# Local attention scores issued alternately for two row halves, with one scaled exponential for each of sixteen heads

**Trace summary.** How to read it: one execution, slowest core, us unless ns; L and a number is a source line. 1 busy time by engine, 2 the same in 40 slices (tenths; PEclk the granted TensorE clock), 3 DMA queues, 4 the chain that set the end, 5 groups by cost and what they waited for, 6 DMA issues and landing times.

```text
span 4240.9 us, 143942 instructions
## 1 busy us (share of the span) xinstructions
PE 3920.6 (92%) x51008; PEld 3164.1 (75%) x51008; DVE 3437.1 (81%) x5289; ACT 2941.3 (69%) x7610; POOL 2726.8 (64%) x3451
## 2 busy tenths in 40 slices
PE   5999799995999999999999999999999999999996
PEld 5888688884777777777777777777777777777775
DVE  7999544445989888898898988989889898898984
ACT  5888577774777767777676776767767777677774
POOL 3333223225877777777777777777777777777772
PEclk9999899997999999999999999999999999999998
DMA  2000000000121111211112111121111211111111
GB/s 81 0 0 0 5 0 0 0 0 23 37 56 34 34 39 31 56 33 31 39 33 53 34 30 39 31 56 32 32 39 31 56 33 31 39 31 37 34 30 44
DMA packets 128483, 131.86 MB, mean 31 GB/s; under 512 B 72001, under 2 KB 81474, under 8 KB 127170
## 3 DMA queue, kind: packets, MB, share of 16 engines
q1 hardware_dynamic: 128066, 126.27, 12.4%
HBM read 23.46 MB, written 2.10 MB: 6 GB/s over the span
## 4 chain that ended last, share of the span: by engine, by line
PE 56%; issue 14%; POOL 12%; DVE 10%; ACT 5%; SPq 1%; POOLq 1%; DMA 1%; DVEq 0%; ACTq 0%
PE bank L1651 6%; PE bank L1699 6%; PE bank L1427 5%; PE bank L1688 5%; PE bank L1429 4%; PE bank L1428 4%; PE bank L1672 4%; PE bank L1496 3%; POOL rsb L627 3%; PE bank L1474 3%; PE bank L1748 3%; DVE n2c L1236 2%; PE bank L1508 2%; DVE rs L1257 2%; PE bank L1534 2%
## 5 line engine op out<-in xcount | busy, mean ns | idle before, releaser
L596 POOL TENSOR_TENSOR rsb<-tu 128x512 f32<-128x512 f32 x768 | 993.1, 1303 | 411.5 <-PE bank L1651 400.7
L1222 DVE TENSOR_TENSOR tu<-bank,tabs 128x1024 f32<-128x1024 f32 x768 | 933.7, 1216 | 231.9 <-POOL rsb L596 101.1
L558 POOL TENSOR_TENSOR P<-P,ri 128x512 f32<-128x512 f32 x256 | 266.6, 1041 | 589.5 <-DVE ri L1129 589.5
L1651 PE MATMUL bank<-ident,rsb 128*128 128x128 f32 x3072 | 497.4, 285 | 116.7 <-POOL rsb L627 105.0
L627 POOL TENSOR_TENSOR rsb<-rsb,rn 128x512 f32<-128x512 f32 x576 | 594.7, 1047 | 1.8 <-issue 1.6
L1427 PE MATMUL bank<-W_high,yTh 128*128 128x512 f32 x1152 | 556.0, 483 | 29.3 <-DVE gT L1322 18.7
L919 ACT ACTIVATE P<-bank,nb,rn 128x64 f32<-128x64 f32 x1536 | 497.3, 413 | 68.9 <-POOL nb L618 60.9
L1651 PEld LDWEIGHTS bank<-ident,rsb 128*128 128x128 f32 x3072 | 343.3, 142 | 195.0 <-issue 104.4
L1428 PE MATMUL bank<-W_low,yTh 128*128 128x512 f32 x1152 | 464.2, 403 | 0.0
L1429 PE MATMUL bank<-W_high,yTl 128*128 128x512 f32 x1152 | 463.7, 402 | 0.0
L1672 PEld LDWEIGHTS bank<-KT,QP 64*32 64x32 f32 x24576 | 362.9, 107 | 87.9 <-issue 87.9
(11 more groups left out here) (138 smaller groups left out, 9024.4 us busy)
## 6 DMA issues: line engine op xcount, KB each, us to landing
QP<-PTs SPq DMA_DIRECT2D x672, 64.0 KB, 2.0
V<-PTs SPq DMA_DIRECT2D x672, 64.0 KB, 2.0
W<-attn_w_dram SPq DMA_DIRECT2D x5, 1536.0 KB, 6.8
xs<-XB SPq DMA_DIRECT2D x48, 128.0 KB
xs<-XB SPq DMA_DIRECT2D x48, 127.0 KB
W<-attn_w_dram SPq DMA_DIRECT2D x5, 512.0 KB, 3.8
F<-up_w_dram SPq DMA_DIRECT2D x6, 384.0 KB, 7.1
XA<-x_dram SPq DMA_DIRECT2D x4, 512.0 KB, 6.2
```

What stands on the lines that cost most here:

```text
L596: pool.tensor_tensor(r, t[:, 0], t[:, 1, :, ::-1, :], ALU.add).then_inc(C.rsum.sem, 1)
L1222: dve.tensor_tensor(t, ps, tb, ALU.mult).then_inc(C.rotated.sem, 1)
L1651: t = pe.transpose(TRPS[i % 2][:, j * T:(j + 1) * T], rsb[:, o:o + 128], ident[:, :])
```

**Starting point.**

| what | value |
|---|---|
| time, median of 3 runs | 4231.08 us (4228.43 to 4234.46) |
| profiled execution, own time | 4242.73 us, span 4240.9 us |
| granted TensorE clock, mean | 0.971 |
| busy: PE, PEld | 3920.6 us (92%), 3164.1 us (75%) |
| busy: DVE | 3437.1 us (81%) |
| busy: ACT | 2941.3 us (69%) |
| busy: POOL | 2726.8 us (64%) |
| chain that ended last, by engine | PE 56%, issue 14%, POOL 12%, DVE 10%, ACT 5% |

**Reference program.**

```python
def attn_layer(x, Wqkv, qs, ksc, Wo):          # 16 heads of 64, windows of 32
    q, k, v = split_heads(x @ Wqkv)
    q = l2norm(q) * qs
    k = l2norm(k) * ksc
    q = q * cos * scale + rotate_half(q) * sin * scale
    k = k * cos * inv + rotate_half(k) * sin * inv
    sim = einsum('bhwie,bhwje->bhwij', windows(q), previous_and_own_window(k)) * 8
    attn = softmax(where(mask, -max, sim))
    return merge_heads(einsum('bhwij,bhwje->bhwie', attn, previous_and_own_window(v))) @ Wo

def ffn_layer(x, g, bln, W1, b1, W2, b2):
    a, gate = split(layernorm(x) * g + bln) @ W1 + b1
    return a * gelu(gate) @ W2 + b2

for i in range(6):
    x = attn_layer(shift_tokens(x), ...) + x
    x = ffn_layer(shift_tokens(x), ...) + x
```

**Patch.**

- The two score groups of a unit become one; its small matmuls alternate between rows 0 to 63 (even heads, one bank) and rows 64 to 127 (odd heads, the other bank). The group starts when both banks are free.
- All sixteen heads take an exponential of their own, with the reciprocal norm as scale and the scaled maximum as bias. The subtraction on VectorE (`below`), the batched exponential (`exps_rest`) and the normalising of q's second chunk go.
- Transposes 0 and 1 (q) wait only for the rotated sum; 2 and 3 (k) for the normalised chunk.
- The feed-forward products use other banks: the gates a projection bank and the two banks of transposes and of x, the linear halves the projection banks and a transpose bank. The turns of every engine are put in a new order.

```diff
-        GATES = [SPS[0], SPS[1], YPS]
-        LINEARS = [PROJ[0], PROJ[1], TRP]
+        GATES = [PROJ[0], TRP, YPS]
+        LINEARS = [PROJ[1], PTP, PROJ[0]]
...
                 def bias(w, r):
...
-                    q = rn[:, p * 2 * H:p * 2 * H + 8].rearrange("t (c r) -> t r c", r=2)[:, r]
-                    pool.tensor_tensor(nb[:, r * 8:r * 8 + 4], mx[:, r * 8:r * 8 + 4], q, ALU.mult)\
+                    q = rn[:, p * 2 * H:p * 2 * H + 16].rearrange("t (c r) -> t r c", r=2)[:, r]
+                    pool.tensor_tensor(nb[:, r * 8:r * 8 + 8], mx[:, r * 8:r * 8 + 8], q, ALU.mult)\
                         .then_inc(C.bias.sem, 1)
...
                 def exps_heads(w, r):
...
-                    act.wait_ge(C.below.sem, C.below.of(n, r + 1))
                     act.wait_ge(C.probT.sem, C.probT.before(n, 1, 2))
                     pv = PL[p].rearrange("t (b h k) -> t h b k", b=2, h=H)
-                    for c in range(4):
+                    for c in range(8):
                         h, k = 2 * c + r, p * 2 * H + 2 * c + r
                         e = act.activation(pv[:, h], SPS[r][:, c * 2 * WIN:(c + 1) * 2 * WIN].rearrange("t (b k) -> t b k", b=2),
                                            ACT.Exp, bias=nb[:, r * 8 + c:r * 8 + c + 1], scale=rn[:, k:k + 1])
                     e.then_inc(C.prob.sem, 1)
-
-                def exps_rest(w):
-                    n, p = w.n, w.p
-                    act.wait_ge(C.below.sem, C.below.of(n, 2))
-                    pv = PL[p].rearrange("t (b k) -> t b k", b=2)[:, :, 8 * WIN:16 * WIN]
-                    act.activation(pv, pv, ACT.Exp).then_inc(C.prob.sem, 1)
...
-                def below(w, r):
-                    n, p = w.n, w.p
-                    dve.wait_ge(C.rowmax.sem, C.rowmax.of(n, r + 1))
-                    pv = PL[p].rearrange("t (b c r k) -> t c r b k", b=2, c=8, r=2)[:, 4:8, r]
-                    dve.tensor_tensor(pv, SPS[r][:, BANK // 2:BANK].rearrange("t (c b k) -> t c b k", c=4, b=2),
-                                      mx[:, r * 8 + 4:(r + 1) * 8].unsqueeze(2).unsqueeze(3).to_broadcast([T, 4, 2, WIN]),
-                                      ALU.add).then_inc(C.below.sem, 1)
...
-                    if i:
-                        pe.wait_ge(C.normed.sem, C.normed.of(n, i))
+                    if i >= 2:
+                        pe.wait_ge(C.normed.sem, C.normed.of(n, i - 1))
                     else:
-                        pe.wait_ge(C.rsum.sem, C.rsum.of(n, 1))
+                        pe.wait_ge(C.rsum.sem, C.rsum.of(n, i + 1))
...
-                def scores(w, r, freed=None):
-                    n, p = w.n, w.p
-                    if freed:
-                        pe.wait_ge(freed.sem, freed.value)
+                def scores(w, *freed):
+                    n, p = w.n, w.p
+                    for f in freed:
+                        if f:
+                            pe.wait_ge(f.sem, f.value)
                     pe.wait_ge(C.qk_sb.sem, C.qk_sb.of(n, 4))
 
-                    pe.wait_ge(C.below.sem, C.below.before(n, r + 1))
-                    pe.wait_ge(C.prob.sem, C.prob.before(n, r + 1))
-                    bank, half = SPS[r], slice(64 * r, 64 * (r + 1))
-                    pe.matmul(bank[:, :].rearrange("t (c k) -> t c k", c=8), identb[:, :],
-                              masks[:, T:T + 2 * WIN].unsqueeze(1).to_broadcast([128, 8, 2 * WIN]),
-                              start=True, stop=False)
+                    pe.wait_ge(C.prob.sem, C.prob.before(n, 2))
+                    for r in range(2):
+                        pe.matmul(SPS[r][:, :].rearrange("t (c k) -> t c k", c=8), identb[:, :],
+                                  masks[:, T:T + 2 * WIN].unsqueeze(1).to_broadcast([128, 8, 2 * WIN]),
+                                  start=True, stop=False)
                     for c in range(8):
                         for b in range(T // WIN):
                             first = 0 if b else WIN
-                            q = QT[p][half, c * T + b * WIN:c * T + (b + 1) * WIN]
                             k0 = (p * 8 + c) * T
-                            k = KT[half, k0 + b * WIN - WIN + first:k0 + (b + 1) * WIN]
-                            mm = pe.matmul(bank[b * WIN:(b + 1) * WIN, c * 2 * WIN + first:(c + 1) * 2 * WIN], q, k,
-                                           start=False, stop=c == 7)
-                    mm.then_inc(C.scores.sem, 1)
+                            for r in range(2):
+                                half = slice(64 * r, 64 * (r + 1))
+                                q = QT[p][half, c * T + b * WIN:c * T + (b + 1) * WIN]
+                                k = KT[half, k0 + b * WIN - WIN + first:k0 + (b + 1) * WIN]
+                                mm = pe.matmul(SPS[r][b * WIN:(b + 1) * WIN, c * 2 * WIN + first:(c + 1) * 2 * WIN], q, k,
+                                               start=False, stop=c == 7)
+                    mm.then_inc(C.scores.sem, 2)
...
                 def turns(t):
-                    t.unit(transpose_qk, -2, 2)
                     t.unit(project, -1, 3)
                     t.unit(transpose_x, 0)
+                    t.unit(transpose_qk, -2, 2)
+                    t.unit(transpose_qk, -2, 3)
                     t.unit(project_v, -2, 0)
                     t.unit(weigh_v, -4, 0)
-                    t.unit(transpose_qk, -2, 3)
                     t.unit(project_v, -2, 1)
+                    t.unit(transpose_qk, -1, 0)
                     t.unit(weigh_v, -4, 1)
-                    t.unit(scores, -2, 0)
-                    t.unit(transpose_qk, -1, 0)
+                    t.unit(scores, -2)
                     t.unit(project, 0, 0)
                     t.unit(project, 0, 1)
-                    t.unit(scores, -2, 1)
-                    t.unit(transpose_qk, -1, 1)
-                    t.unit(project, 0, 2)
                     t.unit(project_out, -4)
-                    t.unit(transpose_qk, -1, 2)
-                    t.unit(project, 0, 3)
-                    t.block(down, -4, t.held_by(CL.qk_sb, -1, 2))
-                    t.block(up_gate, -3, 0, t.held_by(CL.prob, -2, 1))
-                    t.unit(transpose_x, 1)
-                    t.unit(project_v, -1, 0)
+                    t.block(up_gate, -3, 0, t.held_by(CL.rotated, 0, 1), t.filled_by(CF.gate, -4, 3))
+                    t.block(up_linear, -3, 0, t.held_by(CL.rotated, 0, 2), t.filled_by(CF.gate, -4, 1))
+                    t.block(up_gate, -3, 1, t.held_by(CL.qk_sb, -1, 1), t.filled_by(CF.gelu, -4, 2))
+                    t.block(up_linear, -3, 1, t.held_by(CL.qk_sb, -2, 4), t.filled_by(CF.upd, -4, 1))
+                    t.block(up_gate, -3, 2, t.held_by(CL.yT_low, 0, 1), t.filled_by(CF.xnT, -3, 1))
+                    t.unit(project, 0, 2, t.used_by(CF.gelu, -3, 1, 0))
+                    t.unit(project, 0, 3, t.used_by(CF.gate, -3, 1, 0))
+                    t.unit(transpose_qk, -1, 1, t.used_by(CF.gate, -3, 2, 0))
                     t.unit(weigh_v, -3, 0)
...
```

More of the change, by code:

```diff
@@ L712, in turns @@
                     t.unit(bias, 0, 1)
+                    t.unit(stage, 3)
                     t.unit(unit_length, 1, 3)
-                    t.unit(stage, 3)
                     t.unit(rotate_sum, 2, 1)
@@ L720, in turns @@
                     t.unit(bias, 1, 0)
[L721 to L725, removed]
                 all_layers(pool, turns)
@@ L976, in turns @@
                     t.unit(square, -1, 3)
+                    t.unit(exps_heads, -3, 1)
                     t.refill(split_high, 3)
-                    t.unit(exps_rest, -3)
+                    t.unit(store_trans, -2, 2)
                     t.unit(store_o, -4, 0)
-                    t.unit(store_trans, -2, 2)
                     t.unit(store_trans, -2, 3)
+                    t.unit(store_trans, -1, 0)
+                    t.unit(root, -1)
                     t.unit(evac_x, 0)
@@ L984, in turns @@
                     t.unit(store_v, -2, 1)
-                    t.unit(root, -1)
                     t.unit(store_o, -4, 1)
@@ L1007, in turns @@
                     t.table()
+                    t.unit(square, 0, 2)
+                    t.unit(store_trans, -1, 1)
+                    t.unit(square, 0, 3)
+                    t.unit(store_o, -3, 0)
+                    t.unit(exps_heads, -2, 1)
+                    t.unit(store_trans, -1, 2)
+                    t.unit(store_trans, -1, 3)
+                    t.unit(store_trans, 0, 0)
+                    t.unit(evac_x, 1)
+                    t.unit(store_o, -3, 1)
+                    t.unit(store_v, -1, 0)
+                    t.unit(store_v, -1, 1)
+                    t.refill(split_high, 4)
+                    t.refill(split_high, 5)
                     t.unit(root, 0)
-                    t.unit(store_o, -3, 1)
                     t.unit(square, 1, 0)
@@ L1331, in turns @@
                 def turns(t):
+                    t.unit(rotate, -1, 1)
```

(112 more changed lines are left out.)

144 lines of the change are left out of this document (57 added, 87 removed).

**After the run.** Run time went down by 2.8%.

| | before | after |
|---|---|---|
| time, median | 4230.76 us | 4109.3 us (4108.1 to 4122.5) |
| ratio, 95% interval | | 0.9719 (0.9698 to 0.974) |
| profiled execution, span | 4240.9 us | 4107.8 us |
| busy over the span: PE | 3920.6 us | 3771.3 us |
| busy over the span: DVE, ACT, POOL | 3437.1, 2941.3, 2726.8 us | 3131.0, 3240.6, 2568.1 us |

The account below looks back on a forecast made before the run. The prediction took TensorE to set the pace in the six layers, busy 477 of 500 us; 115 us from shorter score records and about 45 us of recovered transpose waits made -160 us: 4070 us, range 3980 to 4190.

Parts of the forecast that it names:

- main cause: Score matmuls on TensorE: alternating records between the array's two row halves lets them overlap, shortening the stream that sets the pace.
- the larger: Small score records on TensorE: 0.6 us saved per unit of 2.05 us, 115 us over 192 units.
- the smaller: Transposes 0 and 1 no longer wait for a normalised chunk: a third to half of transpose waits recovered, about 45 us.
- ScalarE's eight further exponentials: On ScalarE: about 2 us more per unit against 4.8 us free, so off the path in sum.
- The forecast way to a slower kernel: Score and projection banks: 1.5 us more wait per unit and no overlap of halves give about 4475 us; slower 0.14.

**Why the prediction was right, and what it missed.**

The prediction was 4070 us, 160 us less; measured were 4109 us, 121 us less. It named the right main cause; of its two terms, the larger came near its size partly by luck, and the smaller mostly failed.

- **Main cause: the score group is shorter on TensorE, the engine that sets the pace.** From the first mask of a unit's scores to the next work it takes 1.93 us, before 2.70 us. With the scores put back into two groups and all else of the change kept, the kernel took 4211.7 us, so in the new order of turns this is worth 102 of the 121 us. Two things make it up. Issuing the small matmuls alternately for the two row halves is worth 64 us (4173.7 us with the halves in turn inside one group): the records follow each other at 11 ns instead of 14. As the halves write to different PSUM banks, the bank alternates too, and whether rows or banks matter was not separated. Having one run of records behind both masks, instead of mask, records, mask, records, is worth another 38 us.
- **The size of this term** was said to be 0.6 us per unit for the records and 115 us in all. The group lost 0.77 us per unit, 148 us over 192 units, and 102 us of that arrived. Nearly all of the rest went into idle time: from two groups to alternation, all else equal, TensorE is busy for 144 us less in the layers and idle for 42 us more. Its waits in 2600 us of the layers are 96.5 us with two groups, 118.2 with the halves in turn, 127.9 with alternation: the faster the group, the more often the next work is not ready. That 115 us came near 102 was partly luck: alternation alone shortened the records by 0.41 us per unit, not 0.6; the single run behind both masks gave another 0.36 us, which the prediction had left out; and it took all of the saved time as arriving.
- **The step that missed: 45 us recovered because the transposes of q no longer wait.** Those waits did go: the transposes waited 87.1 us for the normalising product in 2600 us of the layers, and 2.1 after. But TensorE's waits together stayed (126.5 and 127.9 us): projections now wait for VectorE's rotations, 65.3 us. All of the change other than the score group is worth about 17 us, not 45, and a part of that can be the higher granted clock (about 0.978 with two groups in the new order, 0.973 before). The prediction took a removed wait for recovered time without asking which wait comes next.
- **ScalarE's eight further exponentials are off the path in the new order**, as predicted. Its busy share rises from 70 to 84% in the layers; with half of the exponentials left out the kernel took 4110.1 us, the same. The prediction argued this from ScalarE's free time alone; in the old order, with about as much of it free, the sixteen exponentials made VectorE's rotations wait 237.4 us for ScalarE's squares of k (46.3 us before).
- **The forecast way to a slower kernel** (both banks free together, feed-forward products in the projection banks) did not come in the new order, but slower kernels lay close. Alternation alone in the old order of turns took 4346 us (+2.8%), the sixteen exponentials alone 4255 us (+0.7%), and both together there, with alternation in three units of four, 4362 us (+3.3%). The prediction treated the new order of turns as a neutral carrier. It is not: putting the output projection back behind the third projection in two of four units, and nothing else, took the new kernel from 4109 to 4293 us (of the 177 us between the two profiled executions, 138 are idle time of TensorE and 40 longer busy time, at a granted clock of 0.967 beside 0.977). After a score group VectorE takes the maxima first and the rotation that frees the projection bank later; 1.8 us of output projection in between hide that. Moving the output projection ahead in the old order, with both parts, gave 15 us (4362 to 4347), so other turns are needed too; which of them was not separated.

The Trainium skill bears on the first point: its page "TensorEngine Tiling (Array Packing)", section Key Properties, says that different tiles of the array can load weights and multiply in parallel, and that changing the tiling mode drains the engine. The first agrees with the 14 and 11 ns above, with the open point of the banks. The second fits the two masks issued together, since that group changes between full-array and small matmuls less often and is 0.36 us shorter (2.70 to 2.34 us); no run here separates a drain from the shorter run-in of one sequence of records.

**What to carry to other kernels.**

Small matmuls that use half of the array's rows are worth trying alternately in the two halves, and masks or other full-array matmuls together ahead of them (64 and 38 us here, once the order of turns fitted); read the gain from start to start of the neighbours on the timeline, not from the records' durations. In a software-pipelined kernel with fixed orders, ask of each shortened group which result the next matmul in the stream needs, on which engine, behind what, and put independent TensorE work there: one misplaced turn cost more than the whole change brought. When a wait disappears, count its time as gained only after looking at what the same engine will wait for next.

**What the runs showed of the hardware.**

A small VectorE operation can be held for the length of a GpSimd operation. The clamp of the norms, 32 elements per partition, took 1307 ns in the mean before and 440 ns after. Its shortest, median and longest time in ns, of before and then of after:

```profile
L1236 DVE TENSOR_SCALAR n2c<-n x192: 170/1669/4076, 1030.5 to 4153.0; 128x32 f32<-128x32 f32 x192
```

```profile
L1221 DVE TENSOR_SCALAR n2c<-n x192: 117/181/4379, 1028.5 to 4010.1; 128x32 f32<-128x32 f32 x192
```

On the timelines of VectorE and of GpSimd before, one such clamp and the product that runs beside it:

```profile
2167.71 1.73 DVE L1236 TENSOR_SCALAR n2c<-n 128x32 f32<-128x32 f32 x1
```

```profile
2167.49 1.91 POOL L634 TENSOR_TENSOR P<-P,ri 128x1024 f32<-128x1024 f32 x1
```

The clamp began after GpSimd's product and ended 0.04 us after it (2169.44 and 2169.40). Before, 144 of the 192 clamps lasted more than 0.5 us, and every one of them ended 0.03 to 0.04 us after the end of a GpSimd operation that ran beside it; after, 58 did. The Trainium skill, page "SBUF — State Buffer", section "SBUF: two separate sides", says that a GpSimd operation and a VectorE operation in a two-port mode (or, where GpSimd reads SBUF, one with two inputs in SBUF) take a shared pair of ports as an exclusive lock for a whole instruction; the trace agrees, though it does not show the mode of the clamp. In the new order most clamps are not held, which gives VectorE 166 us (250.9 less 84.4 us busy) that the prediction did not count; what this is worth in time was not measured by itself.

TensorE's clock fell after some of its waits. Before, behind a wait of 1.76 us for a normalising product that ended at 2194.40 (busy time by engine, then the granted clock as PEclk):

```profile
2193.00:2194.00 1.00, 0.00 (x0) 0.00 (x0) 1.00 (x2) 0.87 (x4) 1.00 (x3) 1.00 0.54 123
2194.00:2195.00 1.00, 0.60 (x5) 0.60 (x5) 1.00 (x3) 1.00 (x4) 1.00 (x2) 0.86 0.42 96
2195.00:2196.00 1.00, 1.00 (x5) 0.81 (x4) 1.00 (x2) 0.17 (x1) 1.00 (x2) 0.50 0.19 43
2196.00:2197.00 1.00, 1.00 (x6) 0.90 (x5) 0.09 (x1) 0.34 (x1) 1.00 (x3) 0.50 0.06 16
2197.00:2198.00 1.00, 1.00 (x6) 1.00 (x6) 0.71 (x1) 1.00 (x4) 1.00 (x3) 0.50 0.00 0
2198.00:2199.00 1.00, 1.00 (x11) 1.00 (x10) 0.52 (x1) 0.93 (x4) 1.00 (x1) 0.94 0.00 0
```

The clock is at its lower level (0.50, 1.2 GHz) for about 3.4 us (0.28, three whole and 0.12 us, by the means 0.86, 0.50 and 0.94), with TensorE busy again, and back at 2.4 GHz after that. An equal wait of 1.76 us that ended at 2130.75 left it at 1.00. Over the whole span the granted clock is 0.971 before and 0.977 after; with these two levels that is some 250 us at 1.2 GHz before and some 190 us after, an estimate from the two means and spans.
